# Two attention layers in one kernel: the softmax row sums are inverted 512 wide on VectorE, in place of 16 wide on VectorE and spread out by GpSimd

## The chip, the cores and the metric

The kernel runs on one core of a Trainium2 chip. The metric is the device time of one launch in microseconds (us), lower is better. TensorE (PE in the profile), VectorE (DVE), ScalarE (ACT), GpSimd (POOL) and the DMA queues of SyncE (SP) each work through a list of their own and wait for one another by semaphores.

## The reference

Two transformer layers work one after the other on `x` (4 batches, 512 rows, 512 features), with a context of the same shape.

```
layer 0: x += proj(attention(ln(x), ln(x), mask = shared));  x += proj(attention(ln(x), ctx, mask = batch));  x += mlp(ln(x))
layer 1: x += proj(attention(ln(x), ctx, mask = keys));       x += mlp(ln(x))
attention: 16 heads of 32 features
    scores = q @ k^T / sqrt(32), masked
    probs  = exp(scores - rowmax) / sum(exp(scores - rowmax))
    out    = probs @ v
mlp: gelu(y @ w1 + b1) @ w2 + b2, 512 -> 2048 -> 512
```

The division by the sum is what the change touches. The kernel applies it after `probs @ v`.

## The kernel before

The work is cut into 20 units, one for each of five kinds (`self`, `cross`, `mlp`, `keys`, `mlp`) and each batch. Twelve of them attend. An attention unit is 16 slots (`attention_slot(u, s)`). A slot handles one quad: one tile of 128 query rows for a group of four heads, whose 4 x 32 features fill the 128 partitions. Slots run over the four query tiles of a group first, then over the groups, so that a group of heads is finished every four slots. There are 48 such groups in all. Each engine's list is an order written out by hand in its own `attention_slot`, and this order is what decides who waits for whom.

In slot s the engines do this, each from the top of its list:

- PE: `scores` of quad s (L823); `values` of quad s-2 (L838), which needs the copies of that quad; then four times `item_turn` of quad s-1 (L800, four transposes of an exponent tile into one of two PSUM banks) with a piece of some linear layer behind each (L696 to L698); after a finished group `reciprocal_turn` (L808), and in some slots `tile_turn` (L792), a transposed input tile. All transposes share two PSUM banks in turn, and one may start only when ACT has emptied the bank of the last but one (`t_free`).
- DVE: in `self` and `cross` units one scaling by the mask over four banks (`mask_scores`, L964); after a finished group `invert` (L995); then `row_minimum` four times (L986, or L980 in `keys` units, where no L964 stands ahead and the scores are read from PSUM), with `tile_low` (L937), `context_low`, `normalise` (L1000) and layer-norm statistics (L930, L932) between them.
- ACT: the last two exponents of quad s-1 (`exponent`, L1148), copies of transposed items 0 and 1 (`copy_item`, L1142), exponent 0 of quad s, copy 2, exponent 1, copy 3, then `copy_reciprocals` (L1156). An exponent needs its row minimum.
- POOL: layer-norm rows (L585), casts (L593), `spread` (L599) after a finished group, residual plus bias (L606), low parts of weights (L575).

A group's row sums lie as 16 columns (4 query tiles x 4 heads). They are inverted, each is repeated 32 times so that 512 columns stand as the features do, the 128x512 tile `rspread` is transposed by PE, copied by ACT into `ctx32`, and multiplied with the attention output on DVE (`normalise`, L1000). After the last attention unit of each chain a `turn_over` does the same for the last group, in the middle of the first MLP matmuls; 46 groups are inverted inside slots and 2 in a turn-over.

Of the kernel before, what the change touches and what calls it, by code (L numbers as in the profile page):

```python
# [4 lines left out]
P = 128  # L5
B, S, D = 4, 512, 512
HEADS, HD = 16, 32
HID = 4 * D
KT = D // P
TT = S // P  # L10
G = P // HD
NG = HEADS // G
# [13 lines left out]
OPENS, ENDS = (0, 3 * B), (2 * B - 1, 4 * B - 1)  # L26
# [14 lines left out]
def body_of(u):  # L41

    return u if u < 2 * B else u - B
# [15 lines left out]
def set_of(u, part=0):  # L59

    return [0, 1, 2 + u % B + part, 7, 8 + u % B + part][u // B]
# [26 lines left out]
def tile_in(u, s):  # L88

    n = u + 1  # L90
    if attends(n) and KINDS[n // B] != "self":
        return ("e", n, s - 5) if 5 <= s < 9 else ("l", n, s - 9) if 9 <= s < 13 else None
    return ("l", n, s - 6) if 6 <= s < 10 else None


def row_tile_in(u, s):

    tile = tile_in(u, s)
    return tile if tile and tile[0] == "l" else None
# [124 lines left out]
def xattn_program(nc, ins, out):  # L224
# [4 lines left out]
    t_no, a_no, d_no, x_no, ln_no = plan.t_no, plan.a_no, plan.d_no, plan.x_no, plan.ln_no  # L229
# [48 lines left out]
    with ctx:  # L278
        def sb(name, shape, dt=f32):
            return nc.alloc_sbuf_tensor(name, shape, dt)  # L280

        def sem(name):
            return ctx.enter_context(nc.semaphore(name))
# [20 lines left out]
        rspread = sb("rspread", [P, S])  # L304
# [10 lines left out]
        minus_half = sb("minus_half", [P, TT])  # L315
        rowmin = sb("rowmin", [P, ITEMS])
        rowsum = sb("rowsum", [P, ITEMS])
        rinv = sb("rinv", [P, TT * G])

        psum = ctx.enter_context(nc.psum_tensor("psum", [P, 8, S], f32))  # L320
        SCORE, TRANS, AV = 0, 4, 6
# [28 lines left out]
        t_done = sem("t_done")  # L350
        t_free = sem("t_free")
        av_done = sem("av_done")
        inv_done = sem("inv_done")
        spread_done = sem("spread_done")
        norm_done = sem("norm_done")
        ctx_hi = sem("ctx_hi")
        ctx_lo = sem("ctx_lo")
# [71 lines left out]
        def slot_pieces(i, slot):  # L429
            return [(i, slot, kt) for kt in range(KT)]  # L430
# [133 lines left out]
        def _(pool):  # L564
# [13 lines left out]
            def normalise_tile(key):  # L578
                n, i = ln_no[key] + 1, x_slot(key)
                pool.wait_ge(ln_mom, n)  # L580
                nc.gpsimd.tensor_scalar(rstd[:, i, 0:1], moments[:, i, 1:2], EPS, None, ALU.add).then_inc(ln_eps, 1)
                pool.wait_ge(ln_eps, n - TT + 1)
                nc.gpsimd.tensor_tensor(rstd[:, i, 1:2], rstd[:, i, 0:1], minus_half[:, 0:1], ALU.pow).then_inc(ln_rstd, 1)
                pool.wait_ge(ln_rstd, n - TT + 1)
                nc.gpsimd.tensor_scalar(xin[:, i, :], xin[:, i, :], moments[:, i, 0:1], rstd[:, i, 1:2],  # L585
                                        ALU.subtract, ALU.mult).then_inc(ln_norm, 1)

            def tile_high(key):
                pool.wait_ge(t_free, t_no[key] + 1)
                before = emptied(key)  # L590
                if before:
                    wait_job(pool, before)
                nc.gpsimd.tensor_copy(activations(key)[0], staged(key)).then_inc(x_hi, 1)  # L593

            def spread(group):
                pool.wait_ge(inv_done, group + 1)
                if group:
                    pool.wait_ge(t_done, t_no["r", group - 1] + 1)
                nc.gpsimd.tensor_copy(rspread[:, :].rearrange("p (n d) -> p n d", d=HD),  # L599
                                      rinv[:, :].unsqueeze(2).broadcast_to([P, TT * G, HD])).then_inc(spread_done, 1)  # L600

            def bias_res(u, t):
                if (u % B, t) == (0, 0):
                    pool.wait_ge(bias_loaded, 16 * (u // B + 1))
                pool.wait_ge(res_loaded[t], 16 * (u + 1))
                nc.gpsimd.tensor_tensor(res[:, t, :], res[:, t, :], obias[:, :], ALU.add).then_inc(res_biased, 1)  # L606

            def mask_part(u, qt):
                pool.wait_ge(mask_loaded[qt], 16 * (u - B + 2 if u else 1))
                if u:  # L610
                    pool.wait_ge(rowmin_done, G * (QUADS * u - TT + qt + 1))
                nc.gpsimd.tensor_scalar(maskadd[:, qt, :], mask[:, qt, :], 1.0, -10000.0, ALU.subtract, ALU.mult)\
                    .then_inc(mask_done, 1)

            def keys_part(u):
                pool.wait_ge(key_loaded[u % 2], 16 * ((u - 3 * B) // 2 + 1))
                if u == 3 * B:
                    pool.wait_ge(d_done, d_no["d", u - 1, 2 * TT - 1] + 1)
                elif u >= 3 * B + 2:
                    pool.wait_ge(rowmin_done, ITEMS * body_of(u - 1))  # L620
                nc.gpsimd.tensor_scalar(maskadd[:, u % 2, :], mask_u8[:, u % 2, :], 1.0, MASKED, ALU.subtract, ALU.mult)\
                    .then_inc(mask_done, 1)

            def attention_slot(u, s):
                n = u + 1
                if tile_in(u, s - 1):
                    tile_high(tile_in(u, s - 1))
                if row_tile_in(u, s + 1):
                    normalise_tile(row_tile_in(u, s + 1))
                if s % TT == 0 and not (u in OPENS and s == 0):  # L630
                    spread(NG * body_of(u) + s // TT - 1)
                if s >= 12:
                    bias_res(u, s - 12)
                if KINDS[n // B] == "cross" and s >= 14:
                    mask_part(n, s - 14)
                if KINDS[u // B] == "cross" and s < 2:
                    mask_part(u, s + 2)
                if KINDS[n // B] == "keys" and s == 11:
                    keys_part(n)
                for piece in highs_in(u, s):  # L640
                    weight_low(piece)

            def turn_over(u):
                n = u + 1
                spread(NG * (body_of(u) + 1) - 1)
                for piece in slot_pieces(set_of(n), 3):
                    weight_low(piece)
                for t in range(TT):
                    bias_res(n, t)
# [42 lines left out]
        def _(pe):  # L692
# [109 lines left out]
                end.then_inc(t_done, 1)  # L802

            def reciprocal_turn(group):
                pe.wait_ge(spread_done, group + 1)
                dst = t_bank(t_no["r", group])
                for qt in range(TT):
                    end = nc.tensor.transpose(dst[:, qt * P:(qt + 1) * P], rspread[:, qt * P:(qt + 1) * P], ident[:, :])  # L808
                end.then_inc(t_done, 1)
# [116 lines left out]
        def _(dve):  # L926
# [63 lines left out]
            def invert(group):  # L990
                dve.wait_ge(exp_done, TT * G * (group + 1))
                if group:
                    dve.wait_ge(spread_done, group)
                c = group % NG * TT * G
                nc.vector.reciprocal(rinv[:, :], rowsum[:, c:c + TT * G]).then_inc(inv_done, 1)  # L995

            def normalise(group):
                dve.wait_ge(t_free, t_no["r", group] + 1)
# [338 lines left out]
```

## Time and profile before

| | us |
|---|---|
| runs | 2172.88 median of 3 (2170.36 to 2173.07) |
| the profiled execution, its own time | 2178.57 |
| its span | 2176.8 |
| PE busy | 2095.5 (96%) |
| ACT busy | 1499.4 (69%) |
| DVE busy | 1273.8 (59%) |
| POOL busy | 680.7 (31%) |

A busy share is an average over attention stages and MLP stages, and the two differ much. The granted TensorE clock was 0.995 of full speed over the span. In the rows further down, a timeline row is: start, duration, engine, line, operation, output<-input, and in brackets the idle time ahead of it and who ended it. Where two rows of an engine overlap a little, the second started while the first was still draining.

### The profile page before, as it was taken

Reading aid. Unit: us, or ns where it says so; the run is one execution under the profiler, and the core shown is the slowest. Engines: PE = TensorE matmul, PEld = TensorE weight load, DVE = VectorE, ACT = ScalarE, POOL = GpSimd, SP = SyncE. Lnnn points to the kernel's source line nnn. Section 1 sums busy time; section 2 is a strip of 40 time slices with the busy share of each in tenths; the row PEclk is TensorE's granted clock in tenths of the full one; section 3 lists DMA queues with packets and bytes.
Section 4 is the critical chain, followed back from the end, with each engine's and each line's share of the span. In section 5 each row is a group of like instructions: output and inputs, shape, how many; then the busy total and the mean of one; then the engine's idle time right before and its main releaser. Section 6 shows DMA issues by size and latency. Waiting matters only on the chain.

```text
span 2176.8 us, 43550 instructions
## 1 busy us (share of the span) xinstructions
PE 2095.5 (96%) x16769; PEld 1596.3 (73%) x16769; DVE 1273.8 (59%) x2401; ACT 1499.4 (69%) x3364; POOL 680.7 (31%) x633
## 2 busy tenths in 40 slices
PE   4999999999999999979999999999999989999999
PEld 3667777767777776758888887667777767888887
DVE  4788888897888888972332325354546453323322
ACT  3888888888888888983452335798988894424522
POOL 3312122261333323525143243140404242441420
PEclk9999999999999999999999999999999999999999
DMA  5000102021111111123213134000202032232121
GB/s 170 11 2 11 50 6 84 26 74 45 59 59 50 50 50 59 40 64 116 97 59 112 39 113 160 31 31 15 67 6 85 11 92 79 68 107 97 59 93 43
DMA packets 73717, 135.52 MB, mean 62 GB/s; under 512 B 8253, under 2 KB 8873, under 8 KB 73513
## 3 DMA queue, kind: packets, MB, share of 16 engines
q1 hardware_dynamic: 71784, 129.59, 18.2%
q10 hardware_dynamic: 1728, 3.15, 0.5%
q8 instruction: 136, 2.23, 0.4%
q14 instruction: 69, 0.56, 0.1%
HBM read 111.73 MB, written 20.97 MB: 61 GB/s over the span
## 4 chain that ended last, share of the span: by engine, by line
PE 84%; DVE 7%; ACT 5%; issue 3%; DMA 0%; POOL 0%; ACTq 0%; SPq 0%; DVEq 0%; POOLq 0%
PE psum L696 18%; PE psum L697 18%; PE psum L698 18%; PE psum L800 13%; PE psum L823 8%; PE psum L838 7%; DVE probs L986 3%; DVE probs L964 2%; PE psum L792 2%; ACT probs L1148 1%; ACT pT L1142 1%; ACT xin L1117 1%; PE psum L808 1%; DVE yT_lo L937 1%; DVE encT_lo L937 0%
## 5 line engine op out<-in xcount | busy, mean ns | idle before, releaser
L1148 ACT ACTIVATE probs<-probs,rowmin 128x512 f32<-128x512 f32 x768 | 550.5, 721 | 44.7 <-DVE rowmin L986 39.1
L1142 ACT ACTIVATE pT<-psum 128x512 f32<-128x512 f32 x768 | 449.8, 594 | 107.8 <-PE psum L800 104.3
L800 PE MATMUL psum<-ident,probs 128*128 128x128 f32 x3072 | 469.3, 277 | 15.5 <-ACT pT L1142 15.2
L800 PEld LDWEIGHTS psum<-ident,probs 128*128 128x128 f32 x3072 | 363.9, 141 | 134.9 <-issue 54.6
L986 DVE CUSTOM_DVE_ANT_0 probs<-probs,maskadd 128x512 f32<-128x512 f32 x512 | 389.4, 802 | 3.3
L964 DVE SCALAR_TENSOR_TENSOR probs<-psum,mask 128x2048 f32<-128x2048 f32 x128 | 293.0, 2289 | 134.4 <-PE psum L823 134.2
L1181 ACT ACTIVATE probs<-psum,vecs 128x512 f32<-128x512 f32 x128 | 88.9, 695 | 343.9 <-PE psum L698 343.9
L838 PEld LDWEIGHTS psum<-pT,v_sb 128*32 128x32 f32 x6144 | 157.2, 110 | 160.7 <-issue 87.6
L575 POOL TENSOR_TENSOR w_lo<-w_raw,w_hi 128x512 fp32r<-128x512 f32 x132 | 178.1, 1367 | 306.2 <-ACT w_hi L1172 295.2
L1013 DVE TENSOR_TENSOR hT_lo<-probs,hT_hi 128x512 fp32r<-128x512 f32 x128 | 94.1, 744 | 268.4 <-ACT hT_hi L1190 268.4
L823 PE MATMUL psum<-k,q 32*128 32x512 f32 x1536 | 222.2, 648 | 10.0 <-DVE rowmin L980 5.0
L980 DVE CUSTOM_DVE_ANT_0 probs<-psum,maskadd 128x512 f32<-128x512 f32 x256 | 163.9, 683 | 115.2 <-PE psum L823 115.2
L954 DVE TENSOR_TENSOR res<-psum,res 128x512 f32<-128x512 f32 x112 | 76.9, 687 | 252.2 <-PE psum L698 251.9
L838 PE MATMUL psum<-pT,v_sb 128*32 128x128 f32 x6144 | 208.9, 277 | 14.3 <-ACT pT L1142 14.0
L696 PE MATMUL psum<-w_hi,hT_hi 128*128 128x512 f32 x512 | 199.3, 389 | 0.0
L698 PE MATMUL psum<-w_hi,hT_lo 128*128 128x512 f32 x512 | 199.2, 389 | 0.0
L697 PE MATMUL psum<-w_lo,hT_hi 128*128 128x512 f32 x512 | 199.2, 389 | 0.0
L1172 ACT ACTIVATE w_hi<-w_raw 128x512 fp32r<-128x512 f32 x208 | 125.4, 628 | 106.9 <-DMA w_raw<-in_L_xattn_w 27.9
L696 PE MATMUL psum<-encT_hi,w_hi 128*128 128x512 f32 x448 | 192.5, 430 | 6.2 <-DVE encT_lo L937 6.2
L696 PE MATMUL psum<-yT_hi,w_hi 128*128 128x512 f32 x448 | 193.6, 432 | 0.0
L599 POOL COPY rspread<-rinv 128x512 f32<-128x512 f32 x48 | 40.4, 842 | 445.0 <-DVE rinv L995 445.0
L697 PE MATMUL psum<-encT_lo,w_hi 128*128 128x512 f32 x448 | 176.6, 394 | 0.0
(78 smaller groups left out, 3624.6 us busy)
## 6 DMA issues: line engine op xcount, KB each, us to landing
w_raw<-in_L_xattn_w SPq DMA_DIRECT2D x80, 256.0 KB, 3.0
resid<-res SPq DMA_DIRECT2D x64, 256.0 KB, 2.1
xin<-resid SPq DMA_DIRECT2D x64, 256.0 KB, 4.6
res<-resid SPq DMA_DIRECT2D x64, 256.0 KB, 3.8
w_raw<-in_L_xattn_proj_w SPq DMA_DIRECT2D x40, 256.0 KB, 2.7
w_raw<-in_L_xattn_fc_w SPq DMA_DIRECT2D x40, 256.0 KB, 4.0
xin<-in_ctx SPq DMA_DIRECT2D x32, 256.0 KB, 4.4
xin<-in_x SPq DMA_DIRECT2D x16, 256.0 KB, 4.6
```

What stands on the lines that cost most here:

```text
L575: nc.gpsimd.tensor_tensor(w_lo[:, slot, kt, :], w_raw[:, n % RAW, :], w_hi[:, slot, kt, :].bitcast(f32), ALU.subtract).then_inc(w_lo_done[ ...
L696: mm(dst, lhs[0], rhs[0], start=first, stop=False)
L697: mm(dst, lhs[0], rhs[1], start=False, stop=False)
L698: return mm(dst, lhs[1], rhs[0], start=False, stop=last)
L800: end = nc.tensor.transpose(dst[:, kt * P:(kt + 1) * P], probs[:, n % PROBS, kt * P:(kt + 1) * P], ident[:, :])
L823: mm(bank(SCORE + g), q32[h, j, qt * P:(qt + 1) * P], k32[h, j, :], start=True, stop=True)\
L838: end = mm(psum[HD * g:HD * (g + 1), AV, qt * P:(qt + 1) * P], v_sb[:, body % 2, kt, c:c + HD], pT[:, g, kt, :], start=kt == 0, stop=kt == ...
L964: nc.vector.scalar_tensor_tensor(out=probs[:, half:half + G, :], in0=psum[:, SCORE:SCORE + G, :], scalar=-SCALE, in1=mask[:, s % TT, :].un ...
L980: nc.vector.tensor_tensor_reduce(out=probs[:, n % PROBS, :], in0=bank(SCORE + g), in1=maskadd[:, u % 2, :], scale=-SCALE, scalar=3.0e38, o ...
L986: nc.vector.tensor_tensor_reduce(out=probs[:, n % PROBS, :], in0=probs[:, n % PROBS, :], in1=maskadd[:, s % TT, :], scale=1.0, scalar=3.0e ...
L1142: nc.scalar.activation(pT[:, n % G, :, :].rearrange("p k q -> p (k q)"), psum[:, TRANS + e % 2, :], ACT.Copy)\
L1148: nc.scalar.activation(probs[:, n % PROBS, :], probs[:, n % PROBS, :], ACT.Exp, bias=rowmin[:, c:c + 1], scale=-1.0, accum_out=rowsum[:, c ...
```

## The change

`rinv`, the tile of 16 inverses, is gone, and so are POOL's `spread` and its semaphore. DVE's `invert` reads each of the 16 sums 32 times (a broadcast dimension of the input pattern) and writes 512 inverses straight into `rspread`. It waits for PE's transposes of the group before, as POOL's copy did. PE's `reciprocal_turn` waits for `inv_done`.

```diff
@@ gpsimd
-            def spread(group):
-                pool.wait_ge(inv_done, group + 1)
-                if group:
-                    pool.wait_ge(t_done, t_no["r", group - 1] + 1)
-                nc.gpsimd.tensor_copy(rspread[:, :].rearrange("p (n d) -> p n d", d=HD),
-                                      rinv[:, :].unsqueeze(2).broadcast_to([P, TT * G, HD])).then_inc(spread_done, 1)
...
-                if s % TT == 0 and not (u in OPENS and s == 0):
-                    spread(NG * body_of(u) + s // TT - 1)
...
-                spread(NG * (body_of(u) + 1) - 1)
@@ tensor, reciprocal_turn
-                pe.wait_ge(spread_done, group + 1)
+                pe.wait_ge(inv_done, group + 1)
@@ vector, invert
                 if group:
-                    dve.wait_ge(spread_done, group)
+                    dve.wait_ge(t_done, t_no["r", group - 1] + 1)
                 c = group % NG * TT * G
-                nc.vector.reciprocal(rinv[:, :], rowsum[:, c:c + TT * G]).then_inc(inv_done, 1)
+                nc.vector.reciprocal(rspread[:, :].rearrange("p (n d) -> p n d", d=HD),
+                                     rowsum[:, c:c + TT * G].unsqueeze(2).broadcast_to([P, TT * G, HD])).then_inc(inv_done, 1)
```

On DVE, in the slot that follows the second finished group (slot 8 of the first unit), the list before reads:

```order
L964 SCALAR_TENSOR_TENSOR probs<-psum,mask 128x2048 [waits t_done,s_done]
L995 RECIPROCAL rinv<-rowsum 128x16 [waits spread_done,exp_done]
L986 ISA probs,rowmin<-probs,maskadd 128x512 [waits s_free]
L986 ISA rowmin 128x1
L937 TENSOR_TENSOR yT_lo<-xin,yT_hi 128x4x128 [waits x_hi]
```

and of the change (its lines are numbered lower, since lines were taken out of the file):

```order
L952 SCALAR_TENSOR_TENSOR probs<-psum,mask 128x2048 [waits t_done,s_done]
L983 RECIPROCAL rspread<-rowsum 128x512 [waits t_done,exp_done]
L974 ISA probs,rowmin<-probs,maskadd 128x512 [waits s_free]
L974 ISA rowmin 128x1
L925 TENSOR_TENSOR yT_lo<-xin,yT_hi 128x4x128 [waits x_hi]
```

The reciprocal keeps its place ahead of all four row minimums of the slot. It is 512 columns wide and waits for a transpose in place of a copy. Nothing else on DVE moves.

On POOL, in the same slots (`spread` of the second and third group and what stands around them), the list before reads:

```order
L585 TENSOR_SCALAR xin<-xin,moments,rstd 128x512 [waits ln_rstd]
L599 COPY rspread<-rinv 128x512 [waits t_done,inv_done]
L593 CAST yT_hi<-xin 128x4x128 [waits t_free] x2
L599 COPY rspread<-rinv 128x512 [waits t_done,inv_done]
L606 TENSOR_TENSOR res<-res,obias 128x512 [waits res_loaded0,bias_loaded]
```

and of the change:

```order
L591 CAST yT_hi<-xin 128x4x128 [waits t_free] x2
L597 TENSOR_TENSOR res<-res,obias 128x512 [waits res_loaded0,bias_loaded]
L597 TENSOR_TENSOR res<-res,obias 128x512 [waits res_loaded1]
L597 TENSOR_TENSOR res<-res,obias 128x512 [waits res_loaded2]
L597 TENSOR_TENSOR res<-res,obias 128x512 [waits res_loaded3]
```

The 48 copies L599 are gone, and with them POOL's waits for DVE. What stood behind a copy no longer waits for one.

## Rows read from the trace of the kernel before

**Rows 1.** The page: busy time by engine; chain that ended last, by engine.

```profile
PE 2095.5 (96%) x16769; PEld 1596.3 (73%) x16769; DVE 1273.8 (59%) x2401; ACT 1499.4 (69%) x3364; POOL 680.7 (31%) x633
...
PE 84%; DVE 7%; ACT 5%; issue 3%; DMA 0%; POOL 0%; ACTq 0%; SPq 0%; DVEq 0%; POOLq 0%
```

**Rows 2.** Busy time by stage: `self`, `cross` and `keys` units.

```profile
core 0: us, PE busy (x) PEld busy (x) DVE busy (x) ACT busy (x) POOL busy (x), PEclk, DMA share, GB/s
...
64.00:440.00 376.00, 370.89 (x3733) 268.86 (x3732) 317.92 (x566) 329.06 (x769) 88.59 (x87) 1.00 0.09 28
440.00:958.00 518.00, 493.04 (x4924) 358.01 (x4921) 454.16 (x775) 444.71 (x1041) 195.08 (x168) 1.00 0.17 57
...
1342.00:1806.00 464.00, 446.27 (x4431) 324.17 (x4430) 231.88 (x634) 400.83 (x940) 124.84 (x128) 0.99 0.15 47
```

**Rows 3.** Groups by line and shape: xcount | busy us, mean ns | idle before.

```profile
L964 DVE SCALAR_TENSOR_TENSOR probs<-psum,mask 128x2048 f32<-128x2048 f32 x128 | 293.0, 2289 | 134.4 <-PE psum L823 134.2
...
L986 DVE DVE_READ_ACCUMULATOR2_ANT rowmin<- 128x1 f32 x512 | 40.4, 79 | 0.0
...
L1000 DVE TENSOR_TENSOR ctx<-psum,ctx 128x512 f32<-128x512 f32 x48 | 32.8, 683 | 3.0 <-PE psum L838 3.0
...
L932 DVE BATCH_NORM_AGGREGATE moments<-stats 128x2 f32<-128x6 f32 x80 | 14.5, 182 | 2.8
L995 DVE RECIPROCAL rinv<-rowsum 128x16 f32<-128x16 f32 x48 | 11.9, 247 | 70.6 <-ACT probs L1148 70.6
L1085 DVE TENSOR_SCALAR xin<-xin,moments,rstd 128x512 f32<-128x512 f32 x4 | 1.9, 541 | 1.5 <-POOL rstd L674 1.5
```

**Rows 4.** Timeline of a slot behind a finished group, `self` unit.

```profile
300.42 0.24 DVE L995 RECIPROCAL rinv<-rowsum 128x16 f32<-128x16 f32 x1
...
300.58 0.65 DVE L986 CUSTOM_DVE_ANT_0 probs<-probs,maskadd 128x512 f32<-128x512 f32 x1
...
300.73 0.98 POOL L599 COPY rspread<-rinv 128x512 f32<-128x512 f32 x1 [26.52 <-DVE rinv L995]
...
301.16 1.09 DVE L986 CUSTOM_DVE_ANT_0 probs<-probs,maskadd 128x512 f32<-128x512 f32 x1
301.33 0.71 ACT L1148 ACTIVATE probs<-probs,rowmin 128x512 f32<-128x512 f32 x1
...
302.04 0.59 ACT L1142 ACTIVATE pT<-psum 128x512 f32<-128x512 f32 x1
...
302.52 0.72 ACT L1148 ACTIVATE probs<-probs,rowmin 128x512 f32<-128x512 f32 x1
...
303.22 0.59 ACT L1142 ACTIVATE pT<-psum 128x512 f32<-128x512 f32 x1
...
303.60 0.60 PE L808 MATMUL psum<-ident,rspread 128*128 128x128 f32 x4
```

**Rows 5.** Timeline of such a slot that also transposes an input tile.

```profile
565.12 0.60 PE L808 MATMUL psum<-ident,rspread 128*128 128x128 f32 x4
...
565.14 0.57 ACT L1142 ACTIVATE pT<-psum 128x512 f32<-128x512 f32 x1
...
565.86 0.63 PE L792 MATMUL psum<-ident,xin 128*128 128x128 f32 x4
```

**Rows 6.** Timeline of such a slot in a `keys` unit.

```profile
1472.30 0.25 DVE L995 RECIPROCAL rinv<-rowsum 128x16 f32<-128x16 f32 x1 [5.09 <-ACT probs L1148]
...
1473.07 0.08 DVE L980 DVE_READ_ACCUMULATOR2_ANT rowmin<- 128x1 f32 x1
...
1474.56 0.71 ACT L1148 ACTIVATE probs<-probs,rowmin 128x512 f32<-128x512 f32 x1
```

**Rows 7.** Timeline of a turn-over, DVE, behind its reciprocal.

```profile
976.70 0.69 DVE L1013 TENSOR_TENSOR hT_lo<-probs,hT_hi 128x512 fp32r<-128x512 f32 x1 [7.33 <-ACT hT_hi L1190]
```

**Rows 8.** Timeline of a `cross` slot with much POOL work.

```profile
476.21 1.72 POOL L606 TENSOR_TENSOR res<-res,obias 128x512 f32<-128x512 f32 x1
476.71 1.77 DVE L986 CUSTOM_DVE_ANT_0 probs<-probs,maskadd 128x512 f32<-128x512 f32 x1
...
479.96 0.63 PE L792 MATMUL psum<-ident,xin 128*128 128x128 f32 x4 [0.97 <-ACT pT L1142]
```

More of the change, by code:

```diff
@@ L317, in xattn_program @@
         rowsum = sb("rowsum", [P, ITEMS])
-        rinv = sb("rinv", [P, TT * G])
         psum = ctx.enter_context(nc.psum_tensor("psum", [P, 8, S], f32))
@@ L353, in xattn_program @@
         inv_done = sem("inv_done")
-        spread_done = sem("spread_done")
         norm_done = sem("norm_done")
```

## The prediction

> **What bounds the kernel now.** I read the page first, for who is busy and what the chain that ended last consists of. PE is busy 96% of the span and is 84% of the chain [rows 1]. So time is lost when PE is made to stand, and an engine that is 59% busy over the span may still make it stand. The table by stage comes next, because the change touches the attention stages only. There PE has almost no idle time: 5 us of 376 in the `self` units, 25 of 518 in the `cross` units, 18 of 464 in the `keys` units, and DVE is 85%, 88% and 50% busy [rows 2]. POOL is a quarter busy or a little more. What the change takes from POOL, nobody waits for at length; what it puts on DVE goes into the engine that is nearest to full in 31 of the 48 places. The third view is the groups by shape, for prices [rows 3], and the fourth the timelines of single slots, for the slack [rows 4 to 8].
>
> **The price of the wide reciprocal.** No row shows a reciprocal of 512 columns. I get it from a slope. On DVE, 2048 columns take 2289 ns and 512 take 683 ns [rows 3]: (2289 - 683) / 1536 = 1.046 ns a column, and 683 - 512 x 1.046 = 148 ns fixed. If the reciprocal ran at that pace, its 16 columns would take 148 + 17 = 165 ns. They take 247 [rows 3]. With the same fixed part, 99 ns are left for 16 columns, 6.2 ns each, about six of DVE's steps. Then 512 columns take 148 + 512 x 6.19 = 3.32 us. It is computed for 512 columns although only 16 values differ, since the broadcast is in what is read. Bounds: with the largest fixed part that a small row can suggest, 182 ns (the aggregate), a column costs 4.06 ns and the whole 2.26 us. With the smallest, 79 ns (the accumulator read), 10.5 ns and 5.46 us. If all of the excess is fixed and a column costs 1.05 ns, it is 0.77 us. If the row that is nearest by shape holds (L1085, one input, 128x512), it is 0.54 us [rows 3]. Those last two need a reason for 80 to 230 ns of extra fixed time in a 16-column operation, and I see none; so I take 3.32, which is 3.07 more than now, at each of 48 places.
>
> A rule of the Trainium skill bears on this. Its page "VectorE: DVE Perf Modes" (section on the 8-slice pipeline, the fixed hardware budget) says that the reciprocal runs an iterative divide with a repeat count of 8. The row agrees that a reciprocal costs several steps a column, with 6 where the rule read plainly has 8. Its result is the first rival below.
>
> **Where 3.07 us land.** The reciprocal stands on DVE ahead of all four row minimums of its slot. In the `self` slot of [rows 4], DVE goes from the reciprocal at 300.42 straight into row minimum 0, which with its accumulator read ends at 301.24; exponent 0 starts on ACT 0.09 later, at 301.33; copy 2 (302.04), exponent 1 (302.52) and copy 3 (303.22) follow with no gap. Copy 2 frees the PSUM bank that PE's transposes of the reciprocals (303.60) go into. Copy 2 ends at 302.63, and [rows 5] show that PE starts about 0.15 after a copy that it waits for (565.14 + 0.57 to 565.86). So the slack is 303.60 - 302.63 - 0.15 = 0.82 us. Behind that wait on PE stand the next scores, the values and all linear work, and PE has nothing else it may take. A delay of 3.07 on DVE becomes a stall of 2.25 on PE. Later slots don't give it back: PE is the engine that is full.
>
> The 46 places in slots fall into kinds, by this same reading of each:
>
> - 18 masked places like that one (the first at 75.42, the last at 885.23 us): 18 x 2.25 = 40.5.
> - 13 masked places with no slack, 12 of them because an input tile is transposed next, which waits for copy 3 as in [rows 5] (the first at 103.92, the last at 914.53), and one at 944.34: 13 x 3.07 = 39.9.
> - 15 places in `keys` units. Here DVE had been waiting 5.09 us for the last exponents before the reciprocal [rows 6], which hides nothing, since the reciprocal waits for them too. But ACT takes exponent 0 at 1474.56, while its row minimum was done at 1473.15: 1.32 us of slack beyond the 0.09, with the 0.82 behind it. Six such places stall 3.07 - 2.14 = 0.93 each, 5.6. Four (1417.31 the first, 1673.47 the last) have none: 12.3. Two stall 1.63, two 2.55, one 0.1: 8.5.
>
> Together 106.7 us. The 2 reciprocals in turn-overs cost nothing: DVE idles 7.33 us behind one, waiting for ACT [rows 7]. If that cover were gone they would cost 6.1 together.
>
> **What POOL's removal gives back.** In [rows 4] POOL's copy runs from 300.73 to 301.71, and row minimum 1, started at 301.16, takes 1.09 instead of the 0.68 of an undisturbed one. That is 0.41 us of DVE in most masked places, yet exponent 1 waits for ACT's own copy 2 there, so PE gains nothing. Four `cross` places have exponent 1 waiting for that row minimum: 4 x 0.4 = 1.6. At four more (474.98 is the first) POOL's residual and weight work makes row minimums take 1.77 [rows 8], and PE already stalls 0.97 by it. Late by 3.07, DVE comes to them when POOL is through: about 1.3 each, 5.2. The hops from DVE to POOL to PE are off the path, as the transposes come 3 us later. The Trainium skill's page "SBUF — State Buffer" (section on who interferes with whom) says that a VectorE operation with two SBUF inputs and a GpSimd operation exclude each other by a lock; the timeline agrees (0.41 longer under the copy), and it is the rule that would speak for this change.
>
> The sum is 106.7 - 6.8 = 99.9 us. The profiled execution took 2178.57, so 2278.5 by its clock; it lay 5.7 above the median of the runs, 2172.88, to which the same sum gives 2273.
>
> **The rivals.**
>
> 1. *Eight steps a column.* If a reciprocal takes 8 steps of 1.046 ns for each column, 16 take 134 of the 247 ns, 113 stay fixed, and 512 take 4.40 us, 4.15 more than now. The same kinds give 18 x 3.33 + 13 x 4.15 + 42.6, less 6.8: 150 us, 2323. Against it stands that 113 ns fixed lies below the 148 of the larger operations; for it, that small operations do come out with less fixed time (79 ns for the accumulator read) [rows 3]. It is also what the rule of the Trainium skill's page above would give.
> 2. *The price is in the fixed part, and the change costs nothing.* At 0.54 us (L1085's row) DVE is late by 0.29. The 18 places with 0.82 slack hide it, the 8 with lock time returned do too, and 5 + 4 places without slack lose 0.29: 2.6 us, within the noise. At 0.77 us it is some 5 us, 2178. This rival decides below about 0.7 us for the reciprocal. The narrow row speaks against it. With more of POOL's locking gone than I count it could even be a gain.
> 3. *The stall is partly taken back.* PE has 48 us of idle time in the attention stages [rows 2]. If the stalls fall on half of it (what PE waits for there comes on time once PE is late), 24 us return: 2249. For it: the 0.97 of [rows 8]. Against it: most waits are for ACT, which becomes late too.
> 4. *The broadcast read or write is slower than a plain one*, or the price is the 5.46 us of the upper bound: about 200 us, 2370. Nothing shows it.
>
> **How the numbers follow.** My forecast (2.8 to 3.7 us a reciprocal, most of it felt on PE) has 0.60, rival 1 0.17, rival 3 0.12, rival 2 0.05, rival 4 0.06. The time is that of the forecast, 2273. The lower bound of the slope (2.26 us) gives 60 - 7 = 53 us, 2226; rival 1 gives 2323. The range 2228 to 2330 holds the forecast, rivals 1 and 3. A measurement of this kernel tells about 0.2%, 4.3 us, from no change. Slower by more than that: all but rival 2 and a part of it, 0.95; within: 0.03; faster: 0.02.
>
> **What would show it.** The profile after should have 48 reciprocals of 128x512 at about 3.3 us, DVE busier by some 130 us (147 for the reciprocals, less 13 to 20 of lock time), POOL less busy by 40, and no L599. PE's busy time should hardly change and its idle time grow by 100: waits for ACT's copy ahead of the transposes of the reciprocals and ahead of input tiles, 2 to 3 us each in masked units and about 1 in most `keys` ones. Row minimum 1 behind a reciprocal should take 0.68. The time ought to come in the stages of `self` (13 places, about 32 us), `cross` (18, about 42) and `keys` (15, about 26), and none in the MLP stages. I'm wrong if the wide reciprocal isn't linear in columns, or if ACT has a reserve that my 0.82 misses.

## The result: 6.2% slower, in the direction forecast; the clock adds to what PE's waits cost

| | before | changed |
|---|---|---|
| median | 2172.81 us (2170.36 to 2173.07) | 2306.2 us (2304.92 to 2315.1) |
| ratio | | 1.0621 (1.0604 to 1.0637) |
| profiled execution: its own time | 2178.57 | 2306.6 |
| its span | 2176.8 | 2304.8 |
| PE busy, idle in the span | 2095.5, 81.3 | 2132.7, 172.1 |
| granted clock, mean | 0.995 | 0.981 |

Forecast were 2273 us, with 2228 to 2330 as the range. The page of the changed kernel (busy time by engine, then the chain that ended last) answers to [rows 1]. Lines are numbered up to 12 lower than before.

```profile
PE 2132.7 (93%) x16769; PEld 1606.7 (70%) x16769; DVE 1398.0 (61%) x2401; ACT 1498.1 (65%) x3364; POOL 634.0 (28%) x585
...
PE 72%; DVE 11%; issue 9%; ACT 8%; DMA 0%; POOL 0%; ACTq 0%; SPq 0%; DVEq 0%; POOLq 0%
```

DVE is 124 us busier and POOL 47 less, much as forecast. PE has the same 16769 instructions and is yet 37 us busier. With the 91 us more of idle time that makes the 128 us of span. The stages, cut at the same work as in [rows 2] (with the first MLP stage between), show where:

```profile
core 0: us, PE busy (x) PEld busy (x) DVE busy (x) ACT busy (x) POOL busy (x), PEclk, DMA share, GB/s
64.00:494.00 430.00, 390.10 (x3747) 276.57 (x3746) 357.63 (x567) 330.43 (x773) 77.86 (x75) 0.96 0.08 26
494.00:1060.00 566.00, 506.85 (x4911) 361.43 (x4910) 487.31 (x774) 442.65 (x1038) 170.80 (x149) 0.97 0.16 52
1060.00:1440.40 380.40, 377.21 (x1809) 311.33 (x1808) 133.61 (x205) 158.29 (x304) 140.42 (x128) 1.00 0.28 88
1440.40:1934.00 493.60, 454.52 (x4444) 326.56 (x4443) 277.82 (x635) 401.60 (x940) 114.85 (x112) 0.99 0.14 46
```

The `self` stage takes 54 us longer, of which 34.8 are PE idle time and 19.2 PE busy time; `cross` 48, 34.2 and 13.8; `keys` 30, 21.4 and 8.2. The MLP stage is not longer. The names are rough here and in the prediction: the groups number 1 to 16 in `self` units, 17 to 32 in `cross` and 33 to 48 in `keys` units, and the first cut (440 before, 494 here) lies ahead of the 14th group's transposes (444.63 and 498.86). So the first stage holds 13 of the 16 `self` groups, and the stage called `cross` begins with the last three; the slot of [rows 8] is one of theirs. The sums by kind of place are not touched by this. The column PEclk falls in the stages in which PE waits more.

The groups by shape price the new operation, and show its effect on the row minimums (802 ns mean before):

```profile
L974 DVE CUSTOM_DVE_ANT_0 probs<-probs,maskadd 128x512 f32<-128x512 f32 x512 | 361.3, 748 | 3.3
...
L983 DVE RECIPROCAL rspread<-rowsum 128x512 f32<-128x512 f32 x48 | 160.7, 3347 | 70.3 <-ACT probs L1137 70.2
```

3347 ns against 3.32 us forecast. A slot of the same kind as in [rows 4] (that one is behind the 9th group, this one behind the 8th; before, both stretches take 27.50 us):

```profile
300.09 3.34 DVE L983 RECIPROCAL rspread<-rowsum 128x512 f32<-128x512 f32 x1
...
303.36 0.63 DVE L974 CUSTOM_DVE_ANT_0 probs<-probs,maskadd 128x512 f32<-128x512 f32 x1
...
304.03 0.72 ACT L1137 ACTIVATE probs<-probs,rowmin 128x512 f32<-128x512 f32 x1 [2.92 <-DVE rowmin L974]
...
304.75 0.58 ACT L1131 ACTIVATE pT<-psum 128x512 f32<-128x512 f32 x1
...
305.47 0.63 PE L796 MATMUL psum<-ident,rspread 128*128 128x128 f32 x4 [2.03 <-ACT pT L1131]
...
306.02 2.03 PE L811 MATMUL psum<-k,q 32*128 32x512 f32 x8
...
307.98 1.82 PE L826 MATMUL psum<-pT,v_sb 128*32 128x128 f32 x32
```

Read it from the top. ACT waits 2.92 us for row minimum 0; copy 2 (L1131 at 304.75) is late by that much; PE waits 2.03 us for it ahead of the group's transposes. This is the chain of the prediction, with 2.03 of idle time where it had 2.25. Then something that it did not have: the scores take 2.03 us where undisturbed ones take 1.14, the values 1.82 where they take 1.08. The stretch that follows PE's wait, and one some microseconds later (columns as in the table of stages):

```profile
306.20:309.20 3.00, 3.00 (x32) 1.42 (x36) 1.02 (x1) 2.77 (x7) 0.00 (x0) 0.50 0.03 5
311.00:317.00 6.00, 6.00 (x67) 4.29 (x66) 3.94 (x10) 5.46 (x14) 0.00 (x0) 1.00 0.00 1
```

PE is busy in both. In the first the granted clock is 0.50, the lower of its two levels (1.2 GHz); in the second 1.00 (2.4 GHz). Three microseconds at the lower level cost about 1.5. Not every wait has this behind it: of the 30 stretches from one group's transposes to the next, up to the 31st group, 15 hold PE work at the lower level. The one to the 4th group has 2.03 us of idle time and takes 29.73 us, the one to the 5th has the same idle time and takes 31.26.

A second surprise is on POOL. In the changed kernel its four residual additions of a `self` unit start here:

```profile
255.50 6.34 POOL L597 TENSOR_TENSOR res<-res,obias 128x512 f32<-128x512 f32 x4 [2.44 <-DMA res<-in_x]
```

They wait only for their DMA. Before, the copy of the third group stood ahead of them and held them until slot 12 (the same unit):

```profile
245.73 0.98 POOL L599 COPY rspread<-rinv 128x512 f32<-128x512 f32 x1 [15.00 <-DVE rinv L995]
...
246.68 6.35 POOL L606 TENSOR_TENSOR res<-res,obias 128x512 f32<-128x512 f32 x4
...
247.18 1.77 DVE L986 CUSTOM_DVE_ANT_0 probs<-probs,maskadd 128x512 f32<-128x512 f32 x1
```

They made row minimums long there too, but PE had no idle time in the stretch around them. Now they run in the slots ahead of slot 12, DVE's row minimums of those slots take 1.75 us instead of 0.68, and PE waits for what depends on them:

```profile
257.27 1.75 DVE L974 CUSTOM_DVE_ANT_0 probs<-probs,maskadd 128x512 f32<-128x512 f32 x1
...
258.95 1.74 DVE L974 CUSTOM_DVE_ANT_0 probs<-probs,maskadd 128x512 f32<-128x512 f32 x1
...
260.42 1.08 PE L826 MATMUL psum<-pT,v_sb 128*32 128x128 f32 x32 [1.77 <-ACT pT L1131]
```

### The profile page after: what moved, and what is told of

Read it like the earlier page. It is cut to its first block, busy times and chain, and to the rows that moved or that the text cites. A ratio compares the mean times of both kernels' runs of the same rounds, so it can differ in the third digit from the quotient of the medians.

```text
span 2304.8 us, 43455 instructions
## 1 busy us (share of the span) xinstructions
PE 2132.7 (93%) x16769; PEld 1606.7 (70%) x16769; DVE 1398.0 (61%) x2401; ACT 1498.1 (65%) x3364; POOL 634.0 (28%) x585
## 4 chain that ended last, share of the span: by engine, by line
PE 72%; DVE 11%; issue 9%; ACT 8%; DMA 0%; POOL 0%; ACTq 0%; SPq 0%; DVEq 0%; POOLq 0%
PE psum L684 15%; PE psum L685 15%; PE psum L686 15%; PE psum L788 10%; PE psum L811 8%; PE psum L826 6%; DVE rspread L983 3%; DVE probs L974 3%; ACT pT L1131 3%; ACT probs L1137 3%; DVE probs L952 2%; PE psum L780 2%; ACT xin L1106 1%; PE psum L796 1%; DVE probs L968 1%
## 5 line engine op out<-in xcount | busy, mean ns | idle before, releaser
L1131 ACT ACTIVATE pT<-psum 128x512 f32<-128x512 f32 x768 | 448.1, 592 | 128.6 <-PE psum L788 126.8
L974 DVE CUSTOM_DVE_ANT_0 probs<-probs,maskadd 128x512 f32<-128x512 f32 x512 | 361.3, 748 | 3.3
L826 PEld LDWEIGHTS psum<-pT,v_sb 128*32 128x32 f32 x6144 | 165.2, 114 | 178.4 <-issue 89.4
L811 PE MATMUL psum<-k,q 32*128 32x512 f32 x1536 | 234.6, 682 | 8.4 <-DVE rowmin L968 4.8
L826 PE MATMUL psum<-pT,v_sb 128*32 128x128 f32 x6144 | 219.7, 286 | 19.7 <-ACT pT L1131 19.5
L983 DVE RECIPROCAL rspread<-rowsum 128x512 f32<-128x512 f32 x48 | 160.7, 3347 | 70.3 <-ACT probs L1137 70.2
L686 PE MATMUL psum<-encT_hi,w_lo 128*128 128x512 f32 x448 | 176.1, 393 | 0.0
```

The source lines that it names most:

```text
L686: return mm(dst, lhs[1], rhs[0], start=False, stop=last)
L811: mm(bank(SCORE + g), q32[h, j, qt * P:(qt + 1) * P], k32[h, j, :], start=True, stop=True)\
L826: end = mm(psum[HD * g:HD * (g + 1), AV, qt * P:(qt + 1) * P], v_sb[:, body % 2, kt, c:c + HD], pT[:, g, kt, :], start=kt == 0, stop=kt == ...
L974: nc.vector.tensor_tensor_reduce(out=probs[:, n % PROBS, :], in0=probs[:, n % PROBS, :], in1=maskadd[:, s % TT, :], scale=1.0, scalar=3.0e ...
L983: nc.vector.reciprocal(rspread[:, :].rearrange("p (n d) -> p n d", d=HD), rowsum[:, c:c + TT * G].unsqueeze(2).broadcast_to([P, TT * G, HD ...
L1131: nc.scalar.activation(pT[:, n % G, :, :].rearrange("p k q -> p (k q)"), psum[:, TRANS + e % 2, :], ACT.Copy)\
```

## The experiments

Times are medians; the kernel before was 2172.7 to 2173.4 beside each. "Idle" and "busy" are PE's, from the profile of the run.

| run | us | ratio to before (interval) | idle | busy | clock |
|---|---|---|---|---|---|
| the change | 2306.2 | 1.0621 (1.0604 to 1.0637) | 172.1 | 2132.7 | 0.981 |
| dve_copy | 2188.75 | 1.0064 (1.0048 to 1.0080) | 91.4 | 2095.6 | 0.995 |
| half_width | 2216.78 | 1.0197 (1.0182 to 1.0213) | 111.3 | 2105.7 | 0.992 |
| wide_and_pool | 2323.42 | 1.0682 (1.0663 to 1.0700) | 175.0 | 2148.3 | 0.971 |
| fill | 2286.24 | 1.0518 (1.0502 to 1.0533) | 116.9 | 2168.4 | 0.993 |
| change_gate | 2317.25 | 1.0661 (1.0643 to 1.0679) | 173.3 | 2147.0 | 0.974 |
| dve_copy_gate | 2185.72 | 1.0053 (1.0039 to 1.0067) | 92.1 | 2091.8 | 0.997 |
| copy_last_gate | 2178.85 | 1.0025 (1.0016 to 1.0033) | 82.6 | 2099.3 | 0.996 |
| scores_first | 2273.63 | 1.0450 (1.0432 to 1.0467) | 148.2 | 2115.7 | 0.991 |
| change_self_gate | 2306.9 | 1.0611 (1.0590 to 1.0633) | 167.0 | 2138.2 | 0.978 |
| split_last_sg | 2199.56 | 1.0122 (1.0105 to 1.0138) | 90.9 | 2109.4 | 0.994 |
| copy_third | 2172.34 | 0.9993 (0.9984 to 1.0002) | 79.9 | 2091.2 | 0.996 |

### Is it the 512 divisions, or that DVE makes the 512 columns?

`dve_copy` takes back the width alone:

```diff
-                nc.vector.reciprocal(rspread[:, :].rearrange("p (n d) -> p n d", d=HD),
-                                     rowsum[:, c:c + TT * G].unsqueeze(2).broadcast_to([P, TT * G, HD])).then_inc(inv_done, 1)
+                nc.vector.reciprocal(rinv[:, :], rowsum[:, c:c + TT * G]).then_inc(rinv_done, 1)
+                dve.wait_ge(rinv_done, group + 1)
+                nc.vector.tensor_copy(rspread[:, :].rearrange("p (n d) -> p n d", d=HD),
+                                      rinv[:, :].unsqueeze(2).broadcast_to([P, TT * G, HD])).then_inc(inv_done, 1)
```

> The change, but DVE inverts 16 columns as before and then spreads them itself with a copy of 128x512; POOL stays out. Theory (the price is the 512 divisions, 6.2 ns a column, and what is late by less than 0.82 us is hidden): reciprocal 0.25 us, copy about 0.5 us, DVE late by some 0.6 us; the 18 places with slack hide it, those without lose it: 2175 to 2183 us, granted clock as before (0.995). Rival (the cost is in having DVE make the 512 columns at all, or in the new waits): nearer to the changed kernel, 2230 to 2300 us.

Measured: 2188.75, busy time and clock as before, and this price for the copy (count, shortest, median, longest in ns):

```profile
L987 DVE COPY rspread<-rinv x48: 426/428/1268, 75.6 to 1814.2; 128x512 f32<-128x512 f32 x48
```

So 512 columns moved are 0.43 us and 512 divided are 3.35. Of the 133 us, 117 go with the division. The 16 that stay were more than expected; they are the subject of the runs with a gate.

`half_width` inverts only 8 of the 16 sums (256 columns); the rest of `rspread` stays at 1.0:

```diff
-                nc.vector.reciprocal(rspread[:, :].rearrange("p (n d) -> p n d", d=HD),
-                                     rowsum[:, c:c + TT * G].unsqueeze(2).broadcast_to([P, TT * G, HD])).then_inc(inv_done, 1)
+                nc.vector.reciprocal(rspread[:, 0:S // 2].rearrange("p (n d) -> p n d", d=HD),
+                                     rowsum[:, c:c + TT * G // 2].unsqueeze(2).broadcast_to([P, TT * G // 2, HD]))\
+                    .then_inc(inv_done, 1)
```

> The change with only the first 8 of the 16 sums inverted, 32 times each, 256 columns; the other half of rspread stays at 1.0 from one memset at the start, so this part of the normalisation is left out. Theory: linear in columns, 0.148 + 256 x 6.25 ns = 1.75 us, DVE late by 1.50. Stalls by the kinds of places: 18 x 0.68 + 13 x 1.50 + 8 = 40 us less 5 of lock time, 2208 us; if stalls this short leave the granted clock alone (0.993 or more) it stays there; if the clock falls in proportion to the idle time of PE, about 13 us more, 2221. Rival (a fixed price per wide reciprocal, not columns): about 2300.

Measured: 2216.78, between the two values expected, with 30 us more idle time than before and 10 more busy time. Its reciprocals:

```profile
L983 DVE RECIPROCAL rspread<-rowsum x48: 1736/1745/1755, 75.6 to 1845.5; 128x256 f32<-128x256 f32 x48
```

A place with slack shows the waited-for copy as forecast, 0.43 us of idle time in place of 2.03:

```profile
287.09 0.63 PE L796 MATMUL psum<-ident,rspread 128*128 128x128 f32 x4 [0.43 <-ACT pT L1133]
```

DVE is late by 1.75 - 0.25 = 1.50 here and by 3.10 in the change; PE's wait grows from 0.43 to 2.03, by the same 1.60. The time from the 7th group's transposes to the 8th's, read from the timelines where the clock is up, is 27.50 us before, 28.12 here and 29.72 in the change (275.75 to 305.47): 0.62 and 2.22 longer, so the slack was 0.88 us in both. Each time 0.19 us of it is not idle time but PE busy time at full clock. I take it that transposes and loads which overlapped the work ahead of them no longer do; no run shows that by itself. Half the width costs a third of the loss.

### Does POOL's removal give anything back?

`wide_and_pool` is the kernel before with the reciprocal made wide:

```diff
-                nc.gpsimd.tensor_copy(rspread[:, :].rearrange("p (n d) -> p n d", d=HD),
-                                      rinv[:, :].unsqueeze(2).broadcast_to([P, TT * G, HD])).then_inc(spread_done, 1)
+                nc.gpsimd.tensor_copy(rspread[:, :], rspread[:, :]).then_inc(spread_done, 1)
...
-                nc.vector.reciprocal(rinv[:, :], rowsum[:, c:c + TT * G]).then_inc(inv_done, 1)
+                nc.vector.reciprocal(rspread[:, :].rearrange("p (n d) -> p n d", d=HD),
+                                     rowsum[:, c:c + TT * G].unsqueeze(2).broadcast_to([P, TT * G, HD])).then_inc(inv_done, 1)
```

> The kernel before with only the width changed: DVE writes 512 inverses into rspread, POOL still copies 128x512 (rspread onto itself), and PE waits for POOL as before. Theory (the width is the whole loss, POOL's part is off the path): the changed kernel's time within 0.3%, 2300 to 2313, because POOL's copy ends before ACT's copy 2 does. Rival (taking POOL out gave back lock time that counts, 7 us by my prediction or more): 2313 to 2325.

Measured: 2323.42, at the end where the rival stood. But by the table the idle time is only 3 us more than in the change, and the busy time 16. What POOL's removal gives back in waits is small; the rest is time at the lower clock. That does not come from the copies: `change_gate` below has as much of it without them. But this kernel holds POOL's additions back until slot 12 as well, so the change is not its right partner. `change_gate` is: it holds them too and has no copies. Against it the copies cost 6 us by the medians (2323.42 and 2317.25, whose runs overlap) and 3 by the profiled spans.

### Is the extra busy time the clock, and does the clock follow PE's waits?

`fill` gives PE useless work in its gap:

```diff
+                if s % TT == 0 and not opening and KINDS[u // B] != "keys":
+                    pe.wait_ge(s_free, quad + 1)
+                    for i in range(7):
+                        g, (j, qt) = i % G, divmod(s, TT)
+                        h = slice(HD * g, HD * (g + 1))
+                        mm(bank(SCORE + g), q32[h, j, qt * P:(qt + 1) * P], k32[h, j, :], start=True, stop=True)
                 if s % TT == 0 and not opening:
                     reciprocal_turn(NG * body_of(u) + s // TT - 1)
```

> The changed kernel with seven extra score matmuls on PE (some 1.9 us of work whose result is overwritten) ahead of each group's transposes in self and cross units, where PE stalled 2 to 3 us. Theory of the clock (the 37 us of extra PE busy time are half-speed stretches that follow PE's stalls): with the gap filled the half-speed stretches of these units vanish and the kernel is faster although it does more work: 2275 to 2285 us, granted clock 0.99 or more. Rival (the clock falls for another reason, load over time or chance): no gain, 2306 or some us more; and if the stalls were not idle time of PE, 31 x 1.9 = 58 us slower.

Measured: 2286.24, 1 us above the range expected and 20 us faster than the change, with 217 more matmuls (434 records). The same slot as above, behind the 8th group; the extra work is the first row:

```profile
299.47 1.99 PE L858 MATMUL psum<-k,q 32*128 32x512 f32 x14
...
301.57 0.63 PE L796 MATMUL psum<-ident,rspread 128*128 128x128 f32 x4
...
302.13 1.14 PE L811 MATMUL psum<-k,q 32*128 32x512 f32 x8
303.20 1.08 PE L826 MATMUL psum<-pT,v_sb 128*32 128x128 f32 x32
```

The transposes are as late as before, but the scores and values behind them take 1.14 and 1.08 us again. The extra group is 61.8 us busy, so PE's own work took 2168.4 - 61.8 = 2106.6, against 2132.7 in the change and 2095.5 before: 26 of the 37 us are back. Stretches with PE work at the lower level are down from 15 of 30 to 3. The theory of the clock stands: only PE's activity in the gaps was altered.

The Trainium skill's page "TensorE: Matmul & The Clock Gate" (part 1) says that a monitor sets the share of clock pulses by how busy PE has lately been. These runs agree: the granted clock is 0.981 with idle gaps of 2 us and 0.993 with the gaps filled.

`scores_first` lets PE do real work instead. In `self` and `cross` units the transposes move behind the next slot's scores:

```diff
                 scores(u, s)
+                if s % TT == 1 and KINDS[u // B] != "keys":
+                    if not (u in OPENS and s == 1):
+                        reciprocal_turn(NG * body_of(u) + s // TT - 1)
+                    if tile_in(u, s - 1):
+                        tile_turn(tile_in(u, s - 1))
...
+                if s % TT == 0 and KINDS[u // B] != "keys":
+                    return
                 if s % TT == 0 and not opening:
                     reciprocal_turn(NG * body_of(u) + s // TT - 1)
```

> The changed kernel with PE's list altered in self and cross units: the next slot's scores (1.07 us) stand ahead of the group's transposes and the input tile's, so that PE has real work while ACT's copy is late. Theory: each of 31 stalls is 1.07 us shorter, 33 us, and shorter stalls leave the clock up more often, 10 to 20 us more: 2253 to 2273. Rival (ACT and DVE are the late ones and stay late, PE waits the same time one instruction further on): 2295 to 2306.

Measured: 2273.63, just above the expectation: 24 us less idle time (33 expected) and 17 less busy time, in a profiled execution that was itself 8 us faster than the median (2265.74). PE's order can win back a quarter of the loss, 33 of 133 us.

### POOL's order

`change_gate` restores only the wait:

```diff
+                if s == 12:
+                    pool.wait_ge(inv_done, NG * body_of(u) + 3)
                 if s >= 12:
                     bias_res(u, s - 12)
```

> The change plus one wait on POOL: in slot 12 its residual additions wait for the third group's inverses, as they did when the copy stood ahead of them. Theory (without the copy POOL does its four additions of a self unit one slot early, and they block DVE's row minimums where PE has no slack; +3.5 us of PE idle in each of three self units): 11 us less idle time and some clock, 2286 to 2295. Rival (the early additions are free, the extra loss of self units is the clock alone): 2303 to 2309.

Measured: 2317.25, 11 us slower than the change, where 11 to 20 us faster was expected. The idle time of the stretches to the 3rd, 7th and 11th group fell as forecast (5.93, 4.92 and 4.91 to 3.66, 2.61 and 2.61), but it rose elsewhere: by 2.4 us in the one to the 16th, 1.3 in the one to the 20th, 0.9 in each of the next two like it. And 22 of the 30 stretches hold PE work at the lower level, in place of 15. The same edit on the first DVE copy, where the clock is up nearly all the time, is easier to read:

> The kernel in which DVE inverts 16 columns and copies them to 512 itself, plus the same wait on POOL in slot 12. That kernel lost 9 us in the self units (3.5, 2.1, 2.0, 1.5 behind the second group of each unit) and gained about 1 in two cross units. Theory: the gate takes those back, 2178 to 2182, between nothing and 0.4% above the kernel before. Rival (the loss is DVE's lateness of 0.5 us, not POOL's order): 2186 to 2190 as without it.

Measured: 2185.72, near the rival's value. But the stretches from one group's transposes to the next, read from the timelines, show two effects that cancel. (Times in us; the 3rd, 7th and 11th group are the third ones of the first three `self` units; the 16th is the last of the fourth `self` unit; the 20th and 24th are the last ones of two `cross` units.)

| stretch | before | dve_copy | dve_copy_gate |
|---|---|---|---|
| to the 3rd | 30.09 | 33.50 | 29.10 |
| to the 7th | 28.56 | 30.62 | 28.98 |
| to the 11th | 28.56 | 30.52 | 28.88 |
| to the 16th | 30.43 | 30.08 | 31.86 |
| to the 20th | 30.88 | 30.61 | 31.69 |
| to the 24th | 30.58 | 29.60 | 30.68 |

In the first three `self` units the gate takes back 7.7 us, 5.4 of them idle time: without it the additions come where they hurt. From the fourth on it costs 1.1 to 1.8 in each (in the stretch to the 16th 0.5 of the 1.8 is idle time, and most of the rest goes with the lower clock). There the kernel before paid for the wait too, and the change had freed it. `change_self_gate`, whose expectation counts the 16th as a `cross` group, has the wait in `self` units only (`if s == 12 and KINDS[u // B] == "self":`).

> The change plus the wait on POOL in slot 12 of self units only. With the wait in all units the self units had 7 to 8 us less PE idle time (3.7, 2.6 and 2.6 in the stretches behind the second group, where the change has 6.4, 5.5 and 5.4) but the cross units up to 3 us more in each, and the clock was low more often. Theory: only the first effect is left, PE idle time 164 us instead of 172; the clock part is not predictable closer than 15 us of busy time either way, so 2285 to 2312. Rival (POOL's order does not matter): idle time 172.

Measured: 2306.9; idle time 167.0, 5 us less (8 expected), and busy time 5.5 more. The first three units gave back 7.4 us of idle time, as expected. But the fourth `self` unit has the wait too, and it costs there: the stretch to the 16th group takes 35.98 us where the change takes 32.27, with 4.93 of idle time for 3.69. A gate for the first three units alone was not run. In the change POOL's early additions cost some 7 us of waits in these three, and in both gated versions of the change the clock took the gain away again.

### Place and burst

`copy_last_gate` puts inversion and DVE copy behind the four row minimums, with PE's transposes behind the next scores in all units (as in `scores_first`) and the gate in all units:

```diff
-                if s % TT == 0 and not (opens and s == 0):
-                    invert(base + s // TT - 1)
                 row_minimum(u, s, 0)
...
                 for g in range(1, G):
                     row_minimum(u, s, g)
+                if s % TT == 0 and not (opens and s == 0):
+                    invert(base + s // TT - 1)
```

> As the last one, but DVE's inversion and copy stand behind the four row minimums of the slot, and PE takes the group's transposes (and the input tile's) behind the next slot's scores. Theory (what costs is DVE work ahead of the row minimums; behind them DVE idles about 1 us a slot): no place is late, and the 0.16 us that the narrow reciprocal cost and POOL's copy lock (0.41 a group) are saved; equal to or slightly faster than the kernel before, 2165 to 2174. Rival (the new place of the transposes delays ACT's copies and the scores): 2178 to 2190.

Measured: 2178.85, between theory and rival: better than the copy ahead of the row minimums by 6.9, still 0.25% behind the kernel before. PE's new order is not free: a stretch between groups that takes 27.50 us before takes 27.65 to 27.67 here.

`split_last_sg` divides all 512 columns, a quarter at the end of each slot, with PE's order as in the last and the gate in `self` units:

```diff
+            def invert_quad(q):
+                group, qt = divmod(q, TT)
+                dve.wait_ge(exp_done, G * (q + 1))
+                if group and qt == 0:
+                    dve.wait_ge(t_done, t_no["r", group - 1] + 1)
+                c = (group % NG * TT + qt) * G
+                nc.vector.reciprocal(rspread[:, qt * P:(qt + 1) * P].rearrange("p (n d) -> p n d", d=HD),
+                                     rowsum[:, c:c + G].unsqueeze(2).broadcast_to([P, G, HD])).then_inc(inv_done, 1)
```

> All 512 columns are still divided by DVE, but as four reciprocals of 128 columns, one behind the row minimums of each slot, and PE takes the group's transposes behind the next slot's scores; POOL's wait in self units only. DVE's work is 48 x 4 x 0.94 = 181 us, 20 more than in the change. Theory (the place and the burst of 3.3 us cost, not DVE's load): DVE idles 1 to 2 us at the end of most slots, so 2178 to 2195 us, granted clock 0.995. Rival (DVE's load itself is the loss, since it is 80 to 88% busy in self and cross units): 2270 to 2310.

Measured: 2199.56. DVE does more division than in the change, in pieces:

```profile
L993 DVE RECIPROCAL rspread<-rowsum x192: 939/947/953, 54.2 to 1827.3; 128x128 f32<-128x128 f32 x192
```

192 x 0.947 = 182 us against 161, and the kernel is 107 us faster than the change. So DVE's load is not the loss. PE's order was moved as well, which was worth 33 us in `scores_first`; the larger part goes with where the divisions stand and how long one holds the row minimums up. No run separates these two. The expectation was 5 us too low.

`copy_third` splits inversion and copy, leaves PE alone and gates POOL in `self` units only:

```diff
+            def spread(group):
+                dve.wait_ge(rinv_done, group + 1)
+                if group:
+                    dve.wait_ge(t_done, t_no["r", group - 1] + 1)
+                nc.vector.tensor_copy(rspread[:, :].rearrange("p (n d) -> p n d", d=HD),
+                                      rinv[:, :].unsqueeze(2).broadcast_to([P, TT * G, HD])).then_inc(inv_done, 1)
...
                 for g in range(1, G):
+                    if g == 3 and s % TT == 0 and not (opens and s == 0):
+                        spread(base + s // TT - 1)
                     row_minimum(u, s, g)
```

> A version meant to beat both: DVE inverts 16 columns where it did before, copies them to 512 columns itself (0.43 us) behind row minimum 2, PE's order is untouched, POOL waits in slot 12 of self units only. Theory: row minimums 0 to 2 are on time and without POOL's lock, the copy is ready 0.1 to 0.3 us ahead of PE's transposes, the cross units keep the 1 us each that the first DVE copy showed: 2166 to 2174 us. Rival (any DVE copy costs some 10 us, as the three versions so far): 2180 to 2188.

Measured: 2172.34 against 2172.7, ratio 0.9993 (0.9984 to 1.0002). It is the best of the eleven, 5.8% faster than the change and not to be told from the kernel before. Its slot:

```profile
300.79 0.24 DVE L985 RECIPROCAL rinv<-rowsum 128x16 f32<-128x16 f32 x1
300.95 0.65 DVE L978 CUSTOM_DVE_ANT_0 probs<-probs,maskadd 128x512 f32<-128x512 f32 x1
...
302.75 0.42 DVE L991 COPY rspread<-rinv 128x512 f32<-128x512 f32 x1
303.09 0.68 DVE L978 CUSTOM_DVE_ANT_0 probs<-probs,maskadd 128x512 f32<-128x512 f32 x1
...
303.97 0.60 PE L800 MATMUL psum<-ident,rspread 128*128 128x128 f32 x4
```

The row minimums of this slot take 0.65 to 0.69 us, and PE reaches the transposes without a wait.

## Why the prediction was right, and where its sum fell short

- *The price of the wide reciprocal: right.* 3.32 us forecast from a 16-column row and the slope of other operations, 3.347 measured. Four widths now lie on one line: 247, 947, 1745 and 3347 ns for 16, 128, 256 and 512 columns, 6.25 ns a column (3100 / 496) and 147 ns fixed. The forecast had 6.19 and 148. Rival 4 (5.46 us) and rival 2 (below 0.8) are out with it. Rival 1 and the rule of the Trainium skill's page "VectorE: DVE Perf Modes" (fixed hardware budget, a repeat count of 8), read as eight steps a column, are refuted: 6.25 ns are six steps of 1.046.
- *The chain from DVE by ACT to PE: right.* 2.22 us a place with slack, 2.03 of it idle time, where 2.25 was forecast, and DVE's lateness passes to PE one for one beyond the slack (0.88 by `half_width`, read as 0.82).
- *What the waits cost in sum: right, and so near by luck.* Idle time rose by 90.8. If each of the 46 places also lost 0.19 of overlap, an estimate from one place, 8.7 come on top: 99.5, against 99.9 forecast. Errors inside cancel. By stage (as cut above), both parts together, `self` is 37.3 where 32 was forecast, `cross` 37.6 for 42, `keys` 24.2 for 26. The `self` value holds some 7 us that I had not counted, POOL's early additions. Rival 3 wanted 24 us of the waits back, 76 us of idle time in place of 100; that did not come.
- *POOL's removal: only half seen.* More lock time came back than the 13 to 20 us said (row minimums 748 ns in the mean, 802 before, so 28 us in 512 of them), and the 6.8 us it was to give the kernel are near the 3 to 6 between `wide_and_pool` and `change_gate`. But "the hops from DVE to POOL to PE are off the path" took POOL's copy as a hop only. It also held back the additions behind it. Without that the first three `self` units lose and the later ones gain: `dve_copy` beats the kernel before by 0.3 to 1.0 us in each of the last three rows of the table above, by 2.6 in four such stretches. That is part of why the `cross` stage came out below its forecast.
- *The step that failed: "PE's busy time should hardly change".* It rose by 37.2 us, 29% of the span's growth. If 8.7 are the lost overlap, 28.5 are work at the lower clock. The trace's record of the clock, laid over PE's busy time, gives 30.8: half of the busy time at 0.50 is 42.4 us, and 11.6 before. (The mean clock, 0.981 of 2304.8 us against 0.995 of 2176.8, has 33 us missing, part of it while PE was idle.) The prediction turned stalls into time at full speed; the runs show that a stall of 2 us can be followed by a stretch at half the clock. 99.5 and 28.5 are the 128 of the profile; the medians differ by 133, since the profiled execution before lay 5.7 above its median.

What stays open is what decides the clock's part. `wide_and_pool` and `change_gate` have 3 and 1 us more idle time than the change and 16 and 14 us more busy time; work at the lower level accounts for it (half of it is 60.0 and 57.7 us, against 42.4). It is not chance of one execution: the four runs of `change_gate` have a clock of 0.974 to 0.976, those of the change 0.976 to 0.981. What the two share is that POOL's additions are held until slot 12 in all units, and `change_self_gate`, which holds them in some, lies between (49.2). Why the same waits of 2.03 us then have the lower clock behind them more often, no run shows. I treat some 15 us of a kernel of this kind as not predictable from its idle time.

## What to carry to other kernels

A broadcast on the input of an operation saves an instruction but not its columns. Here each divided column costs six plain ones, so divide first and spread with a copy (0.25 + 0.43 us against 3.35). Put work that grows behind the instructions that another engine waits for, and count its length against the slack of the next waiter, not its share of the engine's load: the same divisions cost 133 us in one piece ahead of the row minimums, and 27 in quarters behind them with PE's transposes moved back as well. When an instruction that waits is removed from a queue, look at what stood behind it; it may have been held at a good moment.

## What the runs showed of the hardware that I had not expected

- After waits of 2 us PE's granted clock often, in 15 of 30 stretches, stood at 0.50 for some time with PE busy. The change lost some 30 us by it, and seven matmuls of useless work in each gap made the kernel 20 us faster.
- A DVE copy of 128x512 with a repeated input takes 428 ns, less than the 541 of L1085, which also reads two columns of scalars. One of the 48 took 1268.
- A row minimum beside POOL's additions takes 1.75 us instead of 0.68 in the change as in [rows 8]. The Trainium skill's page "SBUF — State Buffer" (who interferes with whom) has the two exclude each other, and these rows agree.
